# Turning the gathered rows of the expert tiles by DMA instead of on TensorE

**Trace summary.** How to read it: one execution, slowest core, us unless ns; L and a number is a source line. 1 busy time by engine, 2 the same in 40 slices (tenths; PEclk the granted TensorE clock), 3 DMA queues, 4 the chain that set the end, 5 groups by cost and what they waited for, 6 DMA issues and landing times. The chain is left out here.

```text
span 1830.7 us, 25331 instructions; the slowest of 8 cores (1813.7 to 1830.7 us)
## 1 busy us (share of the span) xinstructions
PE 1407.4 (77%) x8364; PEld 710.2 (39%) x8364; DVE 812.4 (44%) x1426; ACT 581.9 (32%) x958; POOL 375.4 (21%) x422
## 2 busy tenths in 40 slices
PE   2768988888887888785827957999999999998000
PEld 1334444443443444342415523445454555554000
DVE  2553444544544545544324553234344434443566
ACT  3664343434435444435235522101121222121000
POOL 0000000000000000000001001024454555441763
PEclk9898999999999999887868977999999999999555
DMA  9775556565666774644187701167859678676998
GB/s 187 136 171 90 133 92 105 111 109 95 104 104 102 138 118 102 118 102 103 35 201 128 107 0 54 44 239 228 311 139 342 200 202 275 196 218 231 308 322 287
DMA packets 85359, 287.70 MB, mean 157 GB/s; under 512 B 25520, under 2 KB 26032, under 8 KB 79600
## 3 DMA queue, kind: packets, MB, share of 16 engines
q0 software_dynamic: 54416, 175.10, 45.8%
q1 hardware_dynamic: 30816, 110.98, 18.1%
HBM read 481.71 MB, written 110.62 MB: 324 GB/s over the span
## 5 line engine op out<-in xcount | busy, mean ns | idle before, releaser
L600 PE MATMUL PS_PV<-VP,PTS 128*128 128x512 bf16 x1088 | 273.9, 409 | 0.0
L344 POOL DMA_DIRECT2D wb<-w_img x108 | 57.6, 535 | 920.5 <-PE PS_SO L579 435.3
L1054 DVE TENSOR_TENSOR SCR<-SIL,H 128x512 bf16<-128x512 f32 x79 | 54.4, 689 | 244.7 <-PE H L1282 241.2
L600 PEld LDWEIGHTS PS_PV<-VP,PTS 128*128 128x128 bf16 x1088 | 111.1, 105 | 130.8 <-issue 34.0
L579 PE MATMUL PS_SO<-KP,Q 128*128 128x512 bf16 x664 | 151.7, 382 | 0.0
L408 DVE SCALAR_TENSOR_TENSOR ACC<-ACC,SM,PS_PV 128x1024 f32<-128x1024 f32 x56 | 71.7, 1281 | 179.6 <-PE PS_PV L600 179.6
L547 PE MATMUL PSTP<-IDB,VP 128*128 128x128 bf16 x512 | 45.3, 240 | 128.3 <-ACT VP L474 71.3
L1282 PE MATMUL H<-WBS,SCR 128*128 128x512 bf16 x624 | 141.5, 380 | 0.0
L1180 PE MATMUL H<-XF,WBS 128*128 128x512 bf16 x512 | 123.3, 401 | 1.9 <-DVE APRS L892 1.9
L1066 DVE SCALAR_TENSOR_TENSOR ACC<-WBS,CK,ACC 128x1024 f32<-128x1024 f32 x64 | 82.4, 1287 | 56.8 <-DMA WBS<-ys_d,POSI 56.0
L808 POOL DMA_INDIRECT XIN<-xn_d,TOK x79 | 76.2, 965 | 124.1 <-issue 119.9
(11 more groups left out here) (180 smaller groups left out, 2223.5 us busy)
## 6 DMA issues: line engine op xcount, KB each, us to landing
wb<-w_img POOLq DMA_DIRECT2D x108, 512.0 KB, 8.2
STG<-x_seq SPq DMA_DIRECT2D x64, 512.0 KB, 6.9
ys_d<-APRS SPq DMA_DIRECT2D x40, 512.0 KB
ys_d<-XF SPq DMA_DIRECT2D x39, 512.0 KB
STG<-x_own SPq DMA_DIRECT2D x16, 512.0 KB, 7.7
XOWNF<-x_own SPq DMA_DIRECT2D x16, 512.0 KB, 5.2
out<-ACC SPq DMA_DIRECT2D x16, 512.0 KB, 9.0
WBS<-wb SPq DMA_DIRECT2D x2, 2048.0 KB, 19.6
```

The source lines that it names most:

```text
L344: g.dma_start(dst, src).then_inc(cv_done, 16)
L600: ins = t.matmul(PS_PV[:, half * 512:(half + 1) * 512], PTS[:, lo: lo + 128], vslice(p % 2, kt, half * 512, 512), start=(kt == 0), stop=(k ...
```

**Old kernel.**

| | us |
|---|---|
| time, median of 3 (lowest, highest) | 1829.85 (1827.83, 1839.28) |
| the profiled execution's own time | 1832.42 |
| its span, slowest core (all cores) | 1830.7 (1813.7 to 1830.7) |
| TensorE busy | 1407.4 (77%) |
| VectorE busy | 812.4 (44%) |
| ScalarE busy | 581.9 (32%) |
| GpSimd busy | 375.4 (21%) |

**Computes.**

```python
x = x + attn(layernorm(x), qk, ov)
xt = layernorm(x).reshape(-1, 1024)
weights, indices = gate(xt, gate_w)            # top 4 of 16 experts, of 2 groups of 4
c = zeros((T, 16)).at[arange(T)[:, None], indices].add(weights)
h1 = einsum('td,edi->tei', xt, w1)
h3 = einsum('td,edi->tei', xt, w3)
a = silu(h1) * h3
y = einsum('tei,eid,te->td', a, w2, c)
z = silu(xt @ ws1) * (xt @ ws3) @ ws2
x = x + (y + z).reshape(shape)
```

**Change tried.** The eight transposes on TensorE and the copy on VectorE are gone. SyncE issues a DMA transpose of each tile's gathered rows, from `XIN` to one of four buffers `XT`, three tiles ahead of the tile that is being worked on and on the same queue as the stores to `ys_d`. The two new buffers lie in `XLO`, which is free after the routing (the first transpose waits for its end, `r_wix`). The up product and the next gather into the same `XIN` buffer wait for the transpose's end.

```diff
--- before.py
+++ after.py
@@ -684,7 +684,8 @@
         IDX8 = SCR[:, 16 * NSLOT:24 * NSLOT].bitcast(U32)
         TOT, TE, START, END = (EXPT[:, 16 * i: 16 * i + 16] for i in range(4))
         SCRB = SCR[:, :].bitcast(BF16)
-        XT, AB, AT = SCRB[:, 0:2048], SCRB[:, 2048:3072], SCRB[:, 3072:4096]
+        XT = [SCRB[:, 0:1024], SCRB[:, 1024:2048], XLO[:, 0:1024], XLO[:, 1024:2048]]
+        AB, AT = SCRB[:, 2048:3072], SCRB[:, 3072:4096]
 
         H1 = [ps(f"H1_{i}", [128, 512], F32, stk) for i in range(2)]
         H3 = [ps(f"H3_{i}", [128, 512], F32, stk) for i in range(2)]
@@ -755,7 +756,7 @@
         x_in = [sem(f"x_in{i}") for i in range(4)]
         w13_in = [sem(f"w13_in{i}") for i in range(4)]
         w2_in = [sem(f"w2_in{i}") for i in range(4)]
-        x_tp, x_ev, h1_mm, h3_mm = sem("x_tp"), sem("x_ev"), sem("h1_mm"), sem("h3_mm")
+        xt_done, h1_mm, h3_mm = [sem(f"xt_done{i}") for i in range(4)], sem("h1_mm"), sem("h3_mm")
         h_silu, h_mul, a_tp, a_ev = sem("h_silu"), sem("h_mul"), sem("a_tp"), sem("a_ev")
         y_mm, y_ev0, y_ev1 = sem("y_mm"), sem("y_ev0"), sem("y_ev1")
         y_out = [sem(f"y_out{i}") for i in range(4)]
@@ -776,8 +777,20 @@
             for m in range(NSLOT):
                 s.wait_ge(t_split, 2 * m + 1)
                 s.dma_start(xn_d[m * 128:(m + 1) * 128, :], xrow(m)).then_inc(xn_out[m % 3], 16)
+            def transpose(i):
+                s.wait_ge(x_in[i % 4], 16 * (i // 4 + 1))
+                if i >= 4:
+                    s.wait_ge(h3_mm, i - 3)
+                dst = XT[i % 4].rearrange("p (a b) -> p a b", b=128)
+                s.dma_start_transpose(dst, xin(i)).then_inc(xt_done[i % 4], 16)
+
+            s.wait_ge(r_wix, 1)
+            for i in range(3):
+                transpose(i)
             for i in range(NTILE):
                 j = tile_of(i)
+                if i + 3 < NTILE:
+                    transpose(i + 3)
                 s.wait_ge(y_ev0, i + 1)
                 s.wait_ge(y_ev1, i + 1)
                 s.dma_start(ys_d.rearrange("(p j) d -> p j d", j=NTILE)[:, j, :], ys(i)).then_inc(y_out[i % 4], 16)
@@ -802,7 +815,7 @@
                     for q in range(3):
                         w.wait_ge(xn_out[q], 16 * ((NSLOT - q + 2) // 3))
                 if i >= 4:
-                    w.wait_ge(x_tp, i - 3)
+                    w.wait_ge(xt_done[i % 4], 16 * (i // 4))
                     w.wait_ge(x_in[i % 4], 16 * (i // 4))
                 j = tile_of(i)
                 g.indirect_dma_start(xin(i), None, xn_d,
@@ -1036,12 +1049,6 @@
             for tt in range(8, NSLOT):
                 zadd(tt)
 
-            def xev(i):
-                w.wait_ge(x_tp, i + 1)
-                w.wait_ge(h3_mm, i - 1)
-                v.tensor_copy(two(XT, i, 1024), XTP[:, :]).then_inc(x_ev, 1)
-
-            xev(0)
             for i in range(NTILE + 1):
                 if i >= 1:
                     w.wait_ge(a_tp, i)
@@ -1052,8 +1059,6 @@
                     w.wait_ge(h3_mm, i + 1)
                     w.wait_ge(a_tp, i - 1)
                     v.tensor_mul(two(AB, i, 512), sil(i), H3[i % 2][:, :]).then_inc(h_mul, 1)
-                if i + 1 < NTILE:
-                    xev(i + 1)
                 if i >= 1:
                     w.wait_ge(y_mm, 2 * (i - 1) + 1)
                     w.wait_ge(y_out[(i - 1) % 4], 16 * ((i - 1) // 4))
@@ -1253,14 +1258,6 @@
             for tt in range(8, NSLOT):
                 shared_down(tt)
 
-            def tp_x(i):
-                w.wait_ge(x_in[i % 4], 16 * (i // 4 + 1))
-                w.wait_ge(x_ev, i)
-                for dch in range(8):
-                    ins = t.transpose(XTP[:, dch * 128:(dch + 1) * 128],
-                                      xin(i)[:, dch * 128:(dch + 1) * 128], IDB[:, :])
-                ins.then_inc(x_tp, 1)
-
             def tp_a(i):
                 w.wait_ge(h_mul, i + 1)
                 w.wait_ge(a_ev, i)
@@ -1271,7 +1268,7 @@
                 ins.then_inc(a_tp, 1)
 
             def up(i):
-                w.wait_ge(x_ev, i + 1)
+                w.wait_ge(xt_done[i % 4], 16 * (i // 4 + 1))
                 w.wait_ge(w13_in[i % 4], 16 * (i // 4 + 1))
                 w.wait_ge(s_silu, NHB)
                 w.wait_ge(s_mul, NHB)
@@ -1279,7 +1276,7 @@
                 w.wait_ge(h_mul, i - 1)
                 for ps_h, mm, off in ((H1[i % 2], h1_mm, 0), (H3[i % 2], h3_mm, 4096)):
                     for dch in range(8):
-                        ins = t.matmul(ps_h[:, :], two(XT, i, 1024)[:, dch * 128:(dch + 1) * 128],
+                        ins = t.matmul(ps_h[:, :], XT[i % 4][:, dch * 128:(dch + 1) * 128],
                                        WB[i % 4][:, off + dch * 512: off + (dch + 1) * 512],
                                        start=(dch == 0), stop=(dch == 7))
                     ins.then_inc(mm, 1)
@@ -1296,14 +1293,11 @@
                                        WB[i % 4][:, lo: lo + 512], start=(c == 0), stop=(c == 3))
                     ins.then_inc(y_mm, 1)
 
-            tp_x(0)
             for i in range(NTILE + 1):
                 if i >= 1:
                     tp_a(i - 1)
                 if i < NTILE:
                     up(i)
-                if i + 1 < NTILE:
-                    tp_x(i + 1)
                 if i >= 1:
                     down(i - 1)
```

**Predicted.** TensorE was taken to bound the expert stage; with DMA transposes in series a tile would take 8.2 us instead of 5.85, 79 x 2.35 = 186 us more. Predicted 2015 us, range 1796 to 2230.

**After the run.** Change in run time: +7.6%.

| | before | after |
|---|---|---|
| time, median | 1831.89 us | 1970.99 us |
| ratio (95% interval) | | 1.0756 (1.0694 to 1.0818) |
| span of the profiled core | 1830.7 us | 1975.2 us |
| expert stage on that core, first up product to last down product | 1216.3 to 1688.2, 471.9 us | 1208.3 to 1836.4, 628.1 us |

The change makes the kernel 7.6% slower. The stage that it touches grew by 156 us, and the rest got some 12 us shorter. All ratios and times are of the faster of two states in which the chip runs a kernel; runs with one die slowed, or more than 1.5% above the fastest of their kernel, are left out.

The account below looks back on a forecast made before the run.

Parts of the forecast that it names:

- What the change takes away: Expert stage: TensorE's eight transposes of gathered rows, 0.44 us a tile, 79 times, give 35 us if nothing else ends later.
- one transpose takes about as long as the slower of the plain transfers, and they follow each other on their queue: SyncE's queue, expert stage: 8.2 us a tile instead of 5.85, the stage 186 us more, hence 2015 us.
- The prediction's estimate of 10.5 us for eight such blocks in a row: Expert stage: eight 128x128 DMA transposes at 1309 ns each, 10.5 us a tile, some 2195 us in all.
- The term that was mis-sized: DMA engines, expert stage: 4.3 us of each 5.85 us already taken; a transpose at a store's pace adds 0.67 us.
- The case that the prediction set aside: Expert stage: transposes at the stores' pace hide in the DMA engines' free quarter, 1795 us; faster by over 1% had 0.29.
- Queue order: SyncE's queue: transposes late behind stores; moving the stores would give 1800 to 1890 us. Posed after the forecast, no chance given.

**Why the prediction was right on the side and wrong on the reason.**

The main cause: a DMA transpose of 128x1024 bf16 takes far more time of the 16 shared DMA engines than its 256 KB suggest, and the expert stage has no such time to spare while it loads weights, so that turned rows, gathers and weight loads land late. In the changed kernel the engines of the slowest core were full (103% of 16 engines between 1220 and 1820 us, 74% before), each transpose took 2.9 us of all 16 (2.0 to 2.5 on the other cores), and TensorE waited 161.6 us for turned rows, in 19 of 79 tiles. The kernel went to 1971 us, 1.0756 times the time before. With the weight loads left out it took 1797 us and no product waited. With TensorE still turning the rows and transposes run beside it for nothing, on a queue of their own, TensorE lost 204 us to late gathers and weight loads. That rules out lateness of the turned rows, or the order on a queue, as the whole cause.

- **What the change takes away** was right. The prediction gave 0.44 us a tile, 35 us. Undisturbed tiles took 5.41 us instead of 5.85, and with no weight loads the stage took 428.8 us instead of 471.9 (464 to 466 on six of the eight cores before, so 35 us less there).
- **The side and the size** came out: slower was forecast at 2015 us, and 1971 us was measured. That nearness is partly luck. The forecast had every tile slow by the same amount, 8.2 us; the stage took 628.1 / 79 = 7.95 us a tile, but as 60 tiles without a wait and 19 with waits of 8.5 us on average.
- **The reason was wrong.** The step that failed is "one transpose takes about as long as the slower of the plain transfers, and they follow each other on their queue". The transposes have no such pace of their own: with the weight loads left out one landed 4.9 us after its issue (median), and they served a tile every 5.41 us. In the changed kernel, too, they were not back to back: their packets were in flight in 53% of the time from 1220 to 1820 us. The Trainium skill, "VectorE: DVE Perf Modes", section "The three transpose paths", has 1309 ns for a 128x128 block by DMA. The prediction's estimate of 10.5 us for eight such blocks in a row does not hold for one DMA of all eight, which landed in those 4.9 us.
- **The term that was mis-sized** is the DMA engines' time. The case that the prediction set aside had 0.67 us for a transpose, at a store's pace, and 4.3 + 0.67 = 5.0 us of 5.41. A transpose took 1.67 us of all 16 engines without weight loads and 2.98 us beside them, both as the rise of its queue's time over the whole kernel (1.58 and 2.87 added up from its packets). 4.3 + 1.67 = 6.0 us is already over 5.41, but it is only 0.15 us over the 5.85 before, about 12 us in 79 tiles. 4.3 + 2.98 = 7.3 us comes near the 7.95 us measured, but its price is read from the slow run itself, so it does not foretell the loss: the rest lies in the price that rose beside the weight loads and in lateness in bursts, and no run sets these two apart. The Trainium skill, "Advanced Engine Details and Errata", section "X-Bar Transpose (TRN2)", says that such transposes are as fast as regular DMAs. Here they were not: a plain copy of the same 256 KB in whole rows, in the transpose's place, took 0.60 us of the engines (0.70 by its packets).
- **Where the loss lies between a plain copy and a transpose** was measured in steps. A plain copy of whole rows in the transpose's place gave 1.0058 times the time before: it loses the 35 us again, and TensorE waited 29.6 us for it. The same copy in 256 B pieces, as many packets as the transpose has, gave 1.0326 and 1.23 us of the engines. The transpose gave 1.0756. So the small packets cost about 2.7% of the time, and the turning another 4.3%. The copy in pieces went as two DMAs a tile, and nothing here sets that apart from the size of the pieces. With it the engines had a share of only 0.78 over the stage, yet TensorE waited 83 us for it. The longest of the waits but one, 14.5 us, fell into a burst in which the share was 1.00 to 1.03.
- **Queue order** was a rival. With the stores of the results moved to ScalarE's queue, so that the transposes were alone on SyncE's, the kernel took 1.0834 times the time before, no better than the change.
- **The sum closes.** 161.6 us of waits, and some 34 us in which the up products were slower after a wait, at a lower granted clock (0.85 and 0.81 in the two windows of 100 us from 1300 to 1500 us, 1.00 before; the products were busy 320.3 us in all, and 1264 matmuls at the undisturbed 3.62 us for 16 would be 286 us), less 35 us of transposes, is 161 us. The stage grew by 156.

What is not settled is why a transpose takes more of the engines' time beside weight loads than without (2.02 to 2.87 us on the eight cores, against 1.58 to 2.03). Part of it may be waiting that its packets' time includes: the stores' packets grew as well, from 1.33 us a store to 1.52 to 1.75, and to 2.10 to 2.33 with the unused transposes on a queue of their own. Loading the weights in rows of at most 8 KB instead of 16 KB went with shorter waits for turned rows (110 to 122 us on cores 4 to 7, against 126 to 162), but the kernel took 1985 to 1998 us, so it does not decide whether large packets in between are the reason.

**What to carry to other kernels.**

Work moved from a busy engine to the DMA engines must be sized in time of those engines, not in bytes, and set against the stretches in which they are already full; an average share of 74% hid bursts at 100% (0.98 to 1.04 in windows of 10 us from 1380 to 1430 us), and a lead of three tiles does not help when the sum is too large. A price taken in a quiet stretch can be too low: here it rose from 1.6 to 2.0 us to 2.0 to 2.9 in company. A cheap way to see it ahead of a rewrite is to run the new traffic beside the old path with nobody waiting for it, on a queue of its own. It gives the side and not the size: here the stage grew by 248 us so, against 156 with the change. When TensorE's wait list names an engine that was long done, look at who else was late: with unused transposes beside TensorE's it was a store held behind a transpose on its queue, issued 22.9 us late.

**What the runs showed of the hardware that was not expected.**

- A transpose of 128x1024 bf16 from SBUF to SBUF took 1.58 to 2.03 us of all 16 DMA engines without weight loads and 2.02 to 2.87 us beside them, over the eight cores; a plain copy of the same bytes took 0.70 us in rows of 2 KB and 1.20 us in pieces of 256 B, both beside weight loads and on the slowest core.
- The transpose showed 1,056 packets for 256 KB, the same number as the copy in 256 B pieces, which took about half of its engine time.
- SyncE was held at the issue of a single transpose for as long as 20.7 us in the changed kernel (median 1.4 to 1.5 us, at most 7.4, without weight loads), and whatever it had to issue next waited too.
- With the transposes the engines moved less at a higher share: 199 GB/s at 1.01, against 238 GB/s at 0.74 before, in the same two windows of 100 us.
